# Cross attention and mixture of experts on one core: first steps laid out anew, experts a batch later, other orders in the dense step

## Chip, core and metric

One core of a Trainium2 chip. The metric is the device time of one execution in microseconds (us). The engines: TensorE (PE in the profile; its weight loads are PEld), VectorE (DVE), ScalarE (ACT), GpSimd (POOL), and SyncE (SP), which issues DMAs.

## What is computed

Eight batches of 512 tokens of 512 features. A layer norm, a cross attention of 16 heads over 64 context rows with a causal mask, a residual; then a layer norm, a router that takes the best 2 of 8 experts, these experts and one shared expert, and a residual. All in float32 accuracy.

```python
x = x + _L0_xattn_ref(_layernorm(x, axis=-1), ctx_512, Wq, Wkv_expand, Wout)
x = x + _L0_ffn_ref(_layernorm(x, axis=-1), router_w, wg, wu, wd, sg_w, sg_b, su_w, su_b, sd_w, sd_b)
# _L0_xattn_ref: q = x Wq^T, k, v = ctx Wkv^T, softmax(mask(q k^T / sqrt(32))) v, times Wout^T
# _L0_ffn_ref: top 2 of x router^T; sum over them of score * (silu(x wg) * (x wu)) wd,
#              plus the shared expert with biases
```

## The kernel before

**Numbers in two halves.** TensorE works on float16. Each float32 operand is scaled by a power of two, rounded to a high half, and the rest makes a low half; a product is three matmuls (high by high, high by low, low by high). For activations ScalarE copies the high half out of PSUM (line 698) and VectorE makes the low half (`low`, line 860). Weights are scaled by their largest magnitude: VectorE reduces them (`magnitude`, line 839), TensorE turns and spreads the maxima (`spread_magnitudes`), and `powers` with a chain of small VectorE operations makes the scales.

**Dense steps.** The tokens are 32 tiles of 128, four to a batch. `over_tiles` runs `step(b, j)` for tile = 4b + j on each engine, and each engine works on tiles of several ages in one step: tile itself (statistics and `xn1`), t1 = tile - 1 (turning `xn1`), t2 (q, scores, exponential), t3 (turning the probabilities, values), t4 (turning `attn`, projection, residual `x1`, second statistics, base sum), t5 (`xn2` and its turning), t6 (router). Steps 0 to 7 are written out, the others up to 31 run in a loop (`Fori(2, B)`), steps 32 to 37 are written out again and hold two entries of the next stage each. Each engine has its own queue and works strictly in the order written; semaphores tie the engines.

A layer norm goes through three engines: `stage_stats` and `join_stats` on VectorE (lines 924 and 929), `inv_std` on GpSimd (lines 530, 532, 536), and then the normalizing copy on ScalarE (`xn1` at line 774, `xn2` at line 749).

The orders within a step before:
- TensorE: q (t2), router (t6), turn `attn` (t4), turn probabilities (t3), turn `xn1` (t1), turn `xn2` (t5), scores (t2), projection (t4), values (t3).
- VectorE: first statistics and join (tile), `qT` low (t2), expert magnitudes, `attnT` low, `probsT` lows, `xn1T` low, row maximum and subtraction (t2), `x1` and second statistics (t4), reciprocal, second join (t4), `attn` (t3); expert scales in between at j = 1.
- ScalarE: `qT` high, logits, `xn2` (t5), `attnT`, `probsT`, `xn1T`, `xn2T`, `xn2T_f`, `xn1` (tile), one expert piece, exponential (t2), a second expert piece.
- GpSimd: `inv_std(0, tile)`, `xn2T` low (line 600), low half of the first piece (line 543), key copies at j = 1 and value copies at j = 3 (lines 568, 576), `inv_std(1, t4)`, base sum (line 620), low half of the second piece.

**Experts.** SP loads the raw weights of one expert per batch. VectorE reduces their magnitudes, which go through DRAM to all partitions and back, and `expert_scales` makes the scales. Then the weights are split in six pieces (`pieces_at`: two each at j = 2, 3 and the next j = 0): ScalarE makes the high half and a scaled copy in the one buffer `piece` (`high_piece`), GpSimd the low half from it (`low_piece`).

**Fill.** `first_weights` on VectorE reduces the context, Wk, Wv and Wq, makes their scales, splits keys, values and Wq; `first_products` on TensorE makes keys and all values; tile 0 is turned only behind that. `more_scales` in step 1 does the same for Wout, router, shared expert and bias.

After the dense steps come 32 entries of the shared expert, with the routing spread in them, and 71 entries of routed tiles with gathers and adds by DMA (`entry`).

## Time and profile before

| | us |
|---|---|
| median of 3 runs | 845.55 (842.5 to 845.84) |
| the profiled execution | 844.62 |
| its span in the trace | 842.9 |
| TensorE, VectorE busy | 787.6 (93%), 607.5 (72%) |
| ScalarE, GpSimd busy | 439.8 (52%), 428.1 (51%) |
| mean granted clock of TensorE | 0.976 of full speed |

The page gives busy shares of the whole span, which holds a fill of some 50 us, dense steps up to about 400 us, shared entries up to about 526 us and routed entries after that. TensorE's busy time counts pipelined matmuls, so it says more than the work in it. The timeline view gives start and length of each group of instructions, merged where nothing else stands between, and behind them the idle time of the engine and what ended it.

### The profile page before, as it was taken

How to read it: one execution, taken by the hardware profiler on the slowest of the kernel's cores; microseconds unless marked ns; L12 is line 12 of the kernel's file. 1: busy time of each engine (PE TensorE's matmuls, PEld its weight loads, DVE VectorE, ACT ScalarE, POOL GpSimd, SP SyncE). 2: the span in 40 equal slices, each digit the busy share in tenths (PEclk: the TensorE clock that was granted, in tenths of full speed). 3: DMA queues.
4: the chain of work that ended last, by engine and by line, in shares of the span. 5: the costliest groups of instructions: out<-in, count | busy, mean ns of one | idle time of the engine just before them, and what ended most of it. 6: DMA issues, size and time to landing. Idle time of an engine off the chain costs nothing.

```text
span 842.9 us, 22260 instructions
## 1 busy us (share of the span) xinstructions
PE 787.6 (93%) x7500; PEld 545.4 (65%) x7500; DVE 607.5 (72%) x1196; ACT 439.8 (52%) x805; POOL 428.1 (51%) x530
## 2 busy tenths in 40 slices
PE   4668999999999999989999999999999999999994
PEld 1356777878887888867787877545555555545551
DVE  3878989999999999884468877555555555555552
ACT  2366777777878787866434633333333333333330
POOL 1133876667676767744400010375555666556543
PEclk9679999999999999999999999999999999999997
DMA  8304364635363634255665564698989999889892
GB/s 313 123 27 172 115 211 127 210 125 227 108 233 112 228 106 159 89 158 191 209 211 174 184 224 144 116 165 143 155 144 136 167 143 159 152 146 154 142 146 38
DMA packets 102760, 132.39 MB, mean 157 GB/s; under 512 B 54368, under 2 KB 55392, under 8 KB 101280
## 3 DMA queue, kind: packets, MB, share of 16 engines
q1 hardware_dynamic: 86784, 95.74, 38.5%
q0 software_dynamic: 15904, 35.70, 24.5%
q8 instruction: 44, 0.72, 0.4%
q14 instruction: 28, 0.23, 0.1%
HBM read 71.61 MB, written 52.31 MB: 147 GB/s over the span
## 4 chain that ended last, share of the span: by engine, by line
PE 57%; DVE 10%; issue 6%; DMA 3%; ACT 2%; POOL 2%; SPq 1%; DVEq 0%; POOLq 0%; ACTq 0%
PE psum L1279 38%; PE psum L1327 11%; PE psum L1270 5%; DMA hidT<-xn2T_f 2%; DVE head_max L1007 1%; DVE xy L1020 1%; DVE probsT L860 1%; DVE stats L924 1%; DMA normed_turned<-xn2T 1%; PE psum L1379 1%; DVE xn1T L860 1%; ACT attnT L698 1%; ACT probsT L698 1%; POOL rstd L532 1%; DMA out<-w_q,tabs 1%
## 5 line engine op out<-in xcount | busy, mean ns | idle before, releaser
L678 POOL DMA_INDIRECT out<-w_q,tabs x71 | 112.4, 1584 | 108.6 <-DVE w_q L1259 74.5
L668 POOL DMA_INDIRECT x_in<-normed_tokens,tabs x71 | 70.2, 989 | 132.5 <-DVE tabs L1145 83.9
L1244 DVE SCALAR_TENSOR_TENSOR hid<-psum,tabs,silu_g 128x256 f32<-128x256 f32 x71 | 34.3, 484 | 110.6 <-ACT silu_g L822 109.0
L822 ACT ACTIVATE silu_g<-psum,tabs 128x256 f32<-128x256 f32 x71 | 33.6, 473 | 145.3 <-PE psum L1279 139.1
L1279 PE MATMUL psum<-exp_all,hidT 128*128 x426 | 103.5, 379 | 3.1 <-DMA hidT<-xn2T_f 3.1
L1327 PE MATMUL psum<-xn1T,w_q 128*128 128x128 f16 x1536 | 94.5, 223 | 7.3 <-DVE xn1T L860 7.3
L1279 PE MATMUL psum<-exp_all,probsT 128*128 x420 | 96.4, 379 | 0.0
L1327 PEld LDWEIGHTS psum<-xn1T,w_q 128*128 128x128 f16 x1536 | 89.7, 100 | 7.9 <-DVE xn1T L860 7.6
L1279 PE MATMUL psum<-w_o,attnT 128*128 128x512 f16 x384 | 88.1, 379 | 0.2
L1279 PEld LDWEIGHTS psum<-exp_all,hidT 128*128 128x128 f16 x426 | 41.7, 98 | 54.0 <-issue 5.3
L1259 DVE TENSOR_SCALAR w_q<-psum,y_w 128x512 f32<-128x512 f32 x71 | 53.3, 751 | 21.5 <-PE psum L1279 15.3
L1279 PEld LDWEIGHTS psum<-exp_all,probsT 128*128 128x128 f16 x420 | 41.1, 98 | 41.9
L860 DVE SCALAR_TENSOR_TENSOR probsT<-psum,probsT 128x512 f16<-128x512 f32 x99 | 65.1, 684 | 0.2 <-ACT probsT L698 0.2
L543 POOL TENSOR_TENSOR exp_all<-piece,exp_all 128x512 f32 (+1 forms) x48 | 56.1, 1169 | 14.7 <-ACT piece L698 14.5
L1279 PEld LDWEIGHTS psum<-w_o,attnT 128*128 128x128 f16 x384 | 37.4, 98 | 40.1 <-DVE attnT L985 0.8
L530 POOL TENSOR_SCALAR rstd<-moments 128x1 f32<-128x1 f32 x64 | 14.2, 222 | 95.2 <-DVE moments L929 87.8
L782 ACT ACTIVATE probs<-probs,sc 128x1024 f32<-128x1024 f32 x32 | 36.7, 1148 | 44.6 <-DVE probs L1012 44.6
L698 ACT ACTIVATE probsT<-psum 128x512 f16<-128x512 f32 x99 | 55.4, 597 | 8.3 <-PE psum L1270 8.3
L1379 PE MATMUL psum<-kv_store,qT 128*128 128x256 f16 x384 | 49.8, 277 | 4.7 <-DVE qT L860 4.7
L698 ACT ACTIVATE xn2T_f<-hid 128x256 f16<-128x256 f32 x71 | 29.6, 417 | 39.1 <-DVE hid L1244 38.0
L600 POOL TENSOR_TENSOR xn2T<-xn2T_f,xn2T 128x512 f16<-128x512 f32 x32 | 37.1, 1159 | 24.9 <-ACT xn2T_f L698 22.5
L1279 PE MATMUL psum<-exp_all,xn1T 128*128 x216 | 49.6, 379 | 0.0
(199 smaller groups left out, 1706.2 us busy)
## 6 DMA issues: line engine op xcount, KB each, us to landing
x_in<-x SPq DMA_DIRECT2D x64, 256.0 KB, 3.1
exp_all<-experts SPq DMA_DIRECT2D x8, 1536.0 KB, 8.5
out<-xy SPq DMA_DIRECT2D x32, 256.0 KB, 2.1
normed_tokens<-xn SPq DMA_DIRECT2D x32, 256.0 KB, 2.4
normed_turned<-xn2T SPq DMA_DIRECT2D x32, 256.0 KB, 2.0
w_q<-out SPq DMA_DIRECT2D x32, 256.0 KB, 3.2
out<-w_q SPq DMA_DIRECT2D x32, 256.0 KB, 2.9
probsT<-normed_turned SPq DMA_DIRECT2D x16, 256.0 KB, 3.4
```

Source lines behind the costliest of these rows:

```text
L543: pool.tensor_tensor(split_piece(e, 1, k), piece[:, :], split_piece(e, 0, k), ALU.subtract).then_inc(piece_split, 1)
L600: pool.tensor_tensor(flat(xn2T[:, 1, :, :]), xn2T_f[:, :], flat(xn2T[:, 0, :, :]), ALU.subtract).then_inc(xn2T_ready, 1)
L668: pool.indirect_dma_start(x_in[:, t % 4, :], None, xn_dram, bass.IndirectOffsetOnAxis(gather_at[:, t:t + 1], 0)).then_inc(gathered[t % 4], 16)
L678: pool.indirect_dma_start(out, bass.IndirectOffsetOnAxis(add_at[:, t:t + 1], 0), y[:, t % Y_RING, :], None, bounds_check=TOKENS - 1, oob_i ...
L698: act.activation(dst, src, ACT.Copy, scale=scale).then_inc(done, 1)
L782: act.activation(probs[:, :, :], probs[:, :, :], ACT.Exp, scale=sc[:, S_EXP:S_EXP + 1]).then_inc(probs_ready, 1)
L860: dve.scalar_tensor_tensor(dst, src, scale, high, ALU.mult, ALU.subtract).then_inc(done, 1)
L1259: dve.tensor_scalar(y[:, k % Y_RING, :], bank(DOWN_BANK[k % 2]), y_w[:, tk % 4, :], None, ALU.mult).then_inc(y_ready, 1)
L1270: last = pe.transpose(dst[:, c * P:(c + 1) * P], src[:, c * P:(c + 1) * P], ident[:, :])
L1279: last = pe.matmul(dst, lhsT(a, c), rhs(z, c), start=(c == 0 and a == z == 0), stop=(c == n - 1 and a == 1))
L1327: last = pe.matmul(dst[:, o * P:(o + 1) * P], weights(a, c, o), xT[:, z, c, :], start=(c == 0 and a == z == 0), stop=(c == C - 1 and a == 1))
L1379: last = pe.matmul(dst, qT[:, a, c, :], k_bd[:, z, c, :, :].rearrange("p h k -> p (h k)"), start=(a == z == 0 and (j != 2 or c % 2 == 0)), ...
```

## The change

It has five parts, which the diff shows by engine (cut; a line of "..." marks what is left out).

Order of the magnitudes, loops and pieces: Wout and router now belong to the first group; steps 0 to 11 are written out; pieces come a batch later.

```diff
-M_CTX, M_WK, M_WV, M_WQ, M_WO, M_GU, M_DOWN, M_BIAS, M_R = range(9)
+M_CTX, M_WK, M_WV, M_WQ, M_WO, M_R, M_GU, M_DOWN, M_BIAS = range(9)
...
-MAGS = N_MAG - M_WO
+GROUPS = ((M_CTX, M_GU), (M_GU, N_MAG))
+MAGS = M_GU
...
-    for b in range(2):
+    for b in range(3):
         for j in range(TPB):
             step(b, j)
-    with eng.Fori(2, B) as b:
+    with eng.Fori(3, B) as b:
         for j in range(TPB):
             step(b, j)
...
-    e = found(b - 2 if j == 0 else b - 1)
+    e = found(b - 3 if j == 0 else b - 2)
     return (None, ()) if e is None or j == 1 else (e, ((4, 5), None, (0, 1), (2, 3))[j])
```

SP loads expert b (before b + 1) at j = 2 (before j = 0, and expert 0 ahead of all steps), and sends the magnitudes of expert b - 1 to DRAM at j = 3 and reads those of b - 2 at the next j = 0.

```diff
-        e = found(b + 1)
-        if j == 0 and isinstance(b, int) and b == 2:
+        e = found(b)
+        if j == 0 and found(b - 2) is not None:
+            from_dram(b - 2)
+        if j == 2 and isinstance(b, int) and b == 2:
...
+            sp.wait_ge(v_split, VALUE_PARTS)
+        if j == 2 and e is not None:
+            wait(sp, expert_in, 16 * e)
             load_expert(e)
+        if j == 3 and found(b - 1) is not None:
+            to_dram(b - 1)
```

GpSimd: the low halves of Wout, router and shared weights start later and stand at the front of the step; the six pieces of the last expert come behind the dense steps.

```diff
-        if tile in (2, 3):
-            pool.wait_ge(wo_scaled, 2)
-            for k in range(2 * tile - 4, 2 * tile - 2):
+        if tile in (3, 4):
+            for k in range(2 * tile - 6, 2 * tile - 4):
+                pool.wait_ge(wo_scaled, 2 * (k + 1))
                 low_weights(w_o, wo_raw, k * PIECE, PIECE, wo_split)
         if tile == 4:
-            pool.wait_ge(wsh_scaled, 6)
+            pool.wait_ge(wsh_scaled, 2)
             low_weights(w_r, r_raw, 0, C * E, wsh_split)
-        if tile in (5, 6, 7):
-            for k in range(2 * tile - 10, 2 * tile - 8):
+        if tile in (7, 8, 9):
+            for k in range(2 * tile - 14, 2 * tile - 12):
+                pool.wait_ge(wsh_scaled, 2 * (k + 2))
                 low_weights(w_sh, sh_raw, k * PIECE, PIECE, wsh_split)
     def batch_keys(b):
...
+        if isinstance(tile, int):
+            more_weights(tile)
         if j == 3 and live(t3):
...
-                pool.wait_ge(v_split, 4)
+            if isinstance(t3, int):
+                pool.wait_ge(v_split, 2 if t3 == 0 else VALUE_PARTS)
             pool.wait_ge(ln_rstd[0], tile + 1)
             batch_values(b)
...
+    for k in range(PIECES):
+        low_piece(E - 1, k)
```

ScalarE: Wq first and in halves, values in pairs, weights in pieces over steps 2, 3 and 6 to 8, and another order of `xn2`, `xn1` and the `xn2T` copies; the last expert's pieces in shared entries 10 to 15.

```diff
+        for rows, dst, src in value_parts(0, n):
+            copy(dst, src, sc[rows, S_V:S_V + 1], v_hi)
     def first_weights():
         act.wait_ge(scales_ready, 1)
+        for half in range(2):
+            here = slice(half * C * H // 2, (half + 1) * C * H // 2)
...
+    def weight_piece(dst, raw, start, size, which, done):
+        here = slice(start, start + size)
+        copy(dst[:, 0, here], raw[:, here], inv2[:, which:which + 1], done)
+        copy(raw[:, here], raw[:, here], inv2[:, which:which + 1], done)
+    def more_weights(tile):
+        if tile in (2, 3):
+            act.wait_ge(scales_ready, 2)
+            for k in (2 * tile - 4, 2 * tile - 3):
+                weight_piece(w_o, wo_raw, k * PIECE, PIECE, M_WO, wo_scaled)
+        if tile == 3:
+            weight_piece(w_r, r_raw, 0, C * E, M_R, wsh_scaled)
+        if tile in (6, 7, 8):
+            act.wait_ge(scales_ready, 3)
+            for k in (2 * tile - 12, 2 * tile - 11):
...
             copy(logits[:, bass.ds(t6, 1), :], psum[:, 6, 0:E], sc[:, S_R:S_R + 1], logits_ready)
-        if live(t5):
-            act.wait_ge(ln_rstd[1], t5 + 1)
-            wait(act, xn2_stored[(j + 1) % 2], 16 * (TPB // 2 * b + (j - 5) // 2))
-            act.activation(xn2[:, (j + 1) % 2, 0:H], x1, ACT.Identity, bias=rstd[:, 1, 2:3],
-                           scale=rstd[:, 1, 1:2]).then_inc(xn2_ready, 1)
...
-        if live(t1):
-            act.wait_ge(xn1T_mm, t1 + 1)
-            copy(flat(xn1T[:, 0, :, :]), bank(7), X_UP, xn1T_hi)
+        if live(t1) and not (isinstance(t1, int) and t1 == 0):
+            turn_first(t1)
+        if isinstance(t2, int) and t2 == 0:
+            high_values(1)
+        if live(t5):
+            act.wait_ge(ln_rstd[1], t5 + 1)
+            wait(act, xn2_stored[(j + 1) % 2], 16 * (TPB // 2 * b + (j - 5) // 2))
+            act.activation(xn2[:, (j + 1) % 2, 0:H], x1, ACT.Identity, bias=rstd[:, 1, 2:3],
+                           scale=rstd[:, 1, 1:2]).then_inc(xn2_ready, 1)
+        if live(tile):
+            act.wait_ge(ln_rstd[0], tile + 1)
+            act.activation(xn1[:, :], x_in[:, j % 2, 0:H], ACT.Identity, bias=rstd[:, 0, 2:3],
+                           scale=rstd[:, 0, 1:2]).then_inc(xn1_ready, 1)
         if live(t5):
             act.wait_ge(xn2T_mm, t5 + 1)
             wait(act, xT_stored, 16 * t5)
...
-        if live(tile):
-            act.wait_ge(ln_rstd[0], tile + 1)
-            act.activation(xn1[:, :], x_in[:, j % 2, 0:H], ACT.Identity, bias=rstd[:, 0, 2:3],
-                           scale=rstd[:, 0, 1:2]).then_inc(xn1_ready, 1)
+        if isinstance(t2, int) and t2 == 0:
+            high_values(2)
+        if isinstance(tile, int):
+            more_weights(tile)
         if pieces:
             high_piece(e, pieces[0])
...
             act.activation(probs[:, :, :], probs[:, :, :], ACT.Exp, scale=sc[:, S_EXP:S_EXP + 1]).then_inc(probs_ready, 1)
+        if isinstance(t3, int) and t3 == 0:
+            high_values(3)
         if len(pieces) > 1:
             high_piece(e, pieces[1])
         if isinstance(b, int) and (b, j) == (0, 0):
+            turn_first(0)
             first_weights()
...
                 if HOT_AT <= n < HOT_AT + QUADS:
                     hot_tokens(n - HOT_AT)
+                if ROUTE_AT <= n < ROUTE_AT + PIECES:
+                    high_piece(E - 1, n - ROUTE_AT)
```

VectorE: all of the fill in other places, and in the step: `qT` low first, the second join (now of t5) behind it, expert magnitudes behind `xn1T` low, `attn` ahead of `x1`.

```diff
-        powers(0, M_WO, 1)
+        dve.wait_ge(wo_in, 32)
+        magnitude(M_WO, wo_raw)
+        magnitude(M_R, r_raw)
+        turn_first(0)
+        powers(1)
...
-        link(dve.tensor_scalar(col(sc, S_V), col(inv2, M_WV), col(inv2, M_CTX), KV_UP, ALU.mult, ALU.mult))
+        dve.tensor_scalar(col(sc, S_V), col(inv2, M_WV), col(inv2, M_CTX), KV_UP, ALU.mult, ALU.mult
+                          ).then_inc(scales_ready, 1)
...
+        for half in range(2):
+            here = slice(half * C * H // 2, (half + 1) * C * H // 2)
+            dve.wait_ge(wq_hi, half + 1)
+            low(w_q[:, 1, here], wq_raw[:, here], col(sc, S_TMP), w_q[:, 0, here], wq_split)
...
+    def second_magnitudes():
+        dve.wait_ge(wsh_in, 16)
         magnitude(M_GU, sh_raw[:, 0:GU])
...
         dve.wait_ge(bias_in, 32)
         magnitude(M_BIAS, sh_bias[:, :])
-        magnitude(M_R, r_raw)
-        powers(M_WO, N_MAG, 2)
-        link(dve.tensor_scalar(col(sc, S_X1), col(pow2, M_WV), col(pow2, M_CTX), 1.0 / (KV_UP * W_UP),
-                               ALU.mult, ALU.mult))
-        link(dve.tensor_scalar(col(sc, S_X1), col(sc, S_X1), col(pow2, M_WO), None, ALU.mult))
+        powers(2)
...
-        t1, t2, t3, t4 = [tile - n for n in range(1, 5)]
-        e = found(b)
-        scaled = found(b - 1) if j == 1 else None
+        t1, t2, t3, t4, t5 = [tile - n for n in range(1, 6)]
+        e = found(b - 1)
+        scaled = found(b - 2) if j == 1 else None
+        if live(t2):
+            dve.wait_ge(qT_hi, t2 + 1)
+            low(flat(qT[:, 1, :, :]), bank(5), Q_DOWN, flat(qT[:, 0, :, :]), qT_ready)
+        if live(t5):
+            join_stats(1, t5)
         if live(tile):
             dve.wait_ge(xa_loaded[j % 2], 16 * (TPB // 2 * b + j // 2 + 1))
             stage_stats(0, x_in[:, j % 2, 0:H], tile)
-        if live(tile):
-            join_stats(0, tile)
-        if live(t2):
-            dve.wait_ge(qT_hi, t2 + 1)
-            low(flat(qT[:, 1, :, :]), bank(5), Q_DOWN, flat(qT[:, 0, :, :]), qT_ready)
-        if e is not None and j in ((1, 2, 3) if isinstance(b, int) and b == 0 else (0, 2, 3)):
-            expert_magnitudes(e, max(0, j - 1))
-        if scaled is not None:
-            expert_scales(scaled, 0)
         if live(t4):
             dve.wait_ge(attnT_hi, t4 + 1)
             dve.tensor_tensor(flat(attnT[:, 1, :, :]), bank(4), flat(attnT[:, 0, :, :]),
                               ALU.subtract).then_inc(attnT_ready, 1)
+        if live(tile):
+            join_stats(0, tile)
         if scaled is not None:
...
+        if live(t1) and not (isinstance(t1, int) and t1 == 0):
+            turn_first(t1)
+        if isinstance(t2, int) and t2 == 0:
+            low_values(1)
...
-        if live(t1):
-            dve.wait_ge(xn1T_hi, t1 + 1)
-            low(flat(xn1T[:, 1, :, :]), bank(7), X_UP, flat(xn1T[:, 0, :, :]), xn1T_ready)
-        if scaled is not None:
-            expert_scales(scaled, 3)
+        if e is not None and j != 1:
+            expert_magnitudes(e, max(0, j - 1))
         entry_amid(tile, entry)
...
+        if isinstance(t2, int) and t2 == 0:
+            low_values(2)
+        if live(t3):
+            dve.wait_ge(av_mm, t3 + 1)
+            av = psum[:, 0:2, 0:4 * 2 * VW].rearrange("p n (q w) -> p n q w", w=VW)
+            dve.reciprocal(recip[:, :].rearrange("p (n q) -> p n q", n=2), av[:, :, :, HD]).then_inc(recip_ready, 1)
+        if scaled is not None:
+            expert_scales(scaled, 4)
+        if live(t3):
+            dve.wait_ge(recip_ready, t3 + 1)
+            wait(dve, attnT_mm, t3)
+            dve.tensor_tensor(attn[:, :, :].rearrange("p (n q) d -> p n q d", n=2), av[:, :, :, 0:HD],
...
-        if live(t3):
-            dve.wait_ge(av_mm, t3 + 1)
-            av = psum[:, 0:2, 0:4 * 2 * VW].rearrange("p n (q w) -> p n q w", w=VW)
-            dve.reciprocal(recip[:, :].rearrange("p (n q) -> p n q", n=2), av[:, :, :, HD]).then_inc(recip_ready, 1)
-        if live(t4):
-            join_stats(1, t4)
-        if live(t3):
-            dve.wait_ge(recip_ready, t3 + 1)
-            wait(dve, attnT_mm, t3)
-            dve.tensor_tensor(attn[:, :, :].rearrange("p (n q) d -> p n q d", n=2), av[:, :, :, 0:HD],
-                              recip[:, :].rearrange("p (n q) -> p n q", n=2)[:, :, :, None].to_broadcast(
-                                  [P, 2, NH // 2, HD]), ALU.mult).then_inc(attn_ready, 1)
         if isinstance(b, int) and (b, j) == (0, 0):
             first_weights()
         if isinstance(b, int) and (b, j) == (0, 1):
-            more_scales()
+            first_splits()
+        if isinstance(b, int) and (b, j) == (0, 3):
+            low_values(3)
+        if isinstance(b, int) and (b, j) == (1, 0):
+            second_magnitudes()
+        if isinstance(b, int) and (b, j) == (1, 1):
+            second_scales()
```

TensorE: tile 0 is turned ahead of the first products, values come in pairs, and `xn2` is turned behind the scores instead of ahead of them.

```diff
+        spread_magnitudes(1)
         pe.wait_ge(scales_ready, 1)
...
+        values(0)
+    def turn_first(tile):
+        if isinstance(tile, int) and tile == 1:
+            pe.wait_ge(v_split, 2)
+        if isinstance(tile, int) and tile == TPB + 1:
+            pe.wait_ge(scales_ready, 3)
+        pe.wait_ge(xn1_ready, tile + 1)
+        wait(pe, xn1T_ready, tile)
+        transposes(bank(7), xn1[:, :], C, xn1T_mm)
...
                 transposes(bank(n), probs_flat[:, 4 * P * n:4 * P * n + 4 * P], PAIRS // 2, probsT_mm)
-        if live(t1):
-            pe.wait_ge(xn1_ready, t1 + 1)
-            wait(pe, xn1T_ready, t1)
-            transposes(bank(7), xn1[:, :], C, xn1T_mm)
-        if live(t5):
-            pe.wait_ge(xn2_ready, t5 + 1)
-            wait(pe, logits_ready, t5)
-            transposes(bank(6), xn2[:, (j + 1) % 2, :], C, xn2T_mm)
+        if live(t1) and not (isinstance(t1, int) and t1 == 0):
+            turn_first(t1)
+        if isinstance(t2, int) and t2 == 0:
+            pe.wait_ge(k_split, 1)
+            values(1)
+            values(2)
         entry_amid(tile, entry)
         if live(t2):
...
+        if live(t5):
+            pe.wait_ge(xn2_ready, t5 + 1)
+            wait(pe, logits_ready, t5)
+            transposes(bank(6), xn2[:, (j + 1) % 2, :], C, xn2T_mm)
         if live(t4):
             pe.wait_ge(attnT_ready, t4 + 1)
             if isinstance(t4, int) and t4 == 0:
...
+            turn_first(0)
             first_products()
+        if isinstance(b, int) and (b, j) == (0, 3):
+            pe.wait_ge(v_split, 8)
+            values(3)
```

## Rows read from the trace of the kernel before

**Rows 1.** Windows: stretch, us, busy (count) of PE, PEld, DVE, ACT, POOL, clock, DMA share, GB/s.

```profile
226.00:269.00 43.00, 42.26 (x530) 34.79 (x529) 41.35 (x70) 34.59 (x61) 29.97 (x49) 1.00 0.51 174
```

**Rows 2.** Timeline of ScalarE, the copies that begin steps 10 and 33: start, length.

```profile
129.75 0.60 ACT L698 ACTIVATE qT<-psum 128x512 f16<-128x512 f32 x1 [0.86 <-PE psum L1327]
...
365.67 0.60 ACT L698 ACTIVATE qT<-psum 128x512 f16<-128x512 f32 x1 [0.29 <-PE psum L1327]
```

**Rows 3.** Timeline of all engines, 201 to 207 us, the chain of one step.

```profile
201.28 0.18 DVE L929 BATCH_NORM_AGGREGATE moments<-stats 128x2 f32<-128x6 f32 x1
...
201.69 0.22 POOL L530 TENSOR_SCALAR rstd<-moments 128x1 f32<-128x1 f32 x1 [1.17 <-DVE moments L929]
...
202.33 0.60 ACT L698 ACTIVATE qT<-psum 128x512 f16<-128x512 f32 x1 [0.18 <-PE psum L1327]
...
202.96 0.69 DVE L860 SCALAR_TENSOR_TENSOR qT<-psum,qT 128x512 f16<-128x512 f32 x1
203.00 1.28 POOL L620 TENSOR_TENSOR xy<-xy,sd_bias 128x512 f32<-128x512 f32 x1
...
204.25 1.15 POOL L543 TENSOR_TENSOR exp_all<-piece,exp_all 128x512 f32 x1
...
205.49 0.22 POOL L530 TENSOR_SCALAR rstd<-moments 128x1 f32<-128x1 f32 x1
...
205.79 0.61 ACT L698 ACTIVATE xn2T<-psum 128x512 f16<-128x512 f32 x1
...
206.26 0.62 ACT L698 ACTIVATE xn2T_f<-psum 128x512 f32<-128x512 f32 x1
...
206.57 0.27 POOL L536 TENSOR_SCALAR rstd<-moments,rstd 128x1 f32<-128x1 f32 x1 [0.21 <-POOL rstd L532]
...
206.87 0.81 ACT L774 ACTIVATE xn<-x_in,rstd 128x512 f32<-128x512 f32 x1
```

**Rows 4.** The same view, an expert piece and the exponential, 218 to 222 us.

```profile
218.87 0.75 ACT L698 ACTIVATE piece<-exp_all,esc 128x512 f32 x1
...
219.92 1.16 POOL L543 TENSOR_TENSOR exp_all<-piece,exp_all 128x512 f32 x1 [0.87 <-ACT piece L698]
...
220.43 1.15 ACT L782 ACTIVATE probs<-probs,sc 128x1024 f32<-128x1024 f32 x1 [0.81 <-DVE probs L1012]
```

**Rows 5.** The same view, TensorE's last three pieces of work of a step.

```profile
205.96 2.75 PE L1279 MATMUL psum<-w_o,attnT 128*128 128x512 f16 x12
...
208.55 0.90 PE L1398 MATMUL psum<-kv_store,probsT 128*128 128x66 f16 x24
...
209.29 2.84 PE L1327 MATMUL psum<-xn1T,w_q 128*128 128x128 f16 x48
```

**Rows 6.** Timeline of the fill; last, from the DMA issues, Wout: KB, us to landing.

```profile
5.60 0.43 SPq L453 DMA_DIRECT2D exp_all<-woT  x1
...
9.35 4.80 DVE L839 TENSOR_REDUCE mags<-exp_all 128x1 f32<-128x1024 f32 x4 [4.55 <-DMA exp_all<-wvT]
15.69 0.28 DVE L845 TENSOR_REDUCE mag_max<-psum 4x1 f32<-4x128 f32 x1 [1.54 <-PE psum L1294]
...
17.74 0.21 DVE L873 TENSOR_SCALAR sc<-inv 128x1 f32<-128x1 f32 x1
...
42.09 0.60 ACT L698 ACTIVATE qT<-psum 128x512 f16<-128x512 f32 x1 [4.61 <-PE psum L1327]
42.38 0.14 DVE L839 TENSOR_REDUCE mags<-sh_bias 128x1 f32<-128x4 f32 x1
...
47.50 0.17 DVE L920 TENSOR_SCALAR inv<-inv 128x5 f32<-128x5 f32 x1
...
exp_all<-woT SPq DMA_DIRECT2D x1, 1024.0 KB, 9.4
```

**Rows 7.** TensorE's longest wait near the loop's end, and the windows view behind it.

```profile
375.69 0.74 PE L1270 MATMUL psum<-ident,attn 128*128 128x128 f32 x4 [2.93 <-DVE attn L1036]
...
376.00:379.50 3.50, 3.50 (x23) 3.44 (x21) 1.55 (x3) 2.75 (x5) 1.61 (x3) 0.52 0.25 91
```

158 lines of the change are left out of this document (77 added, 81 removed).

## The prediction

> **What bounds the kernel now.** I read the windows first. Between 226 and 269 us, four batches of dense steps deep in the loop, TensorE is busy for 42.26 of 43.00 us and VectorE for 41.35 [rows 1]. TensorE is the bound, and VectorE stands right behind it. ScalarE has 8.4 us to spare there and GpSimd 13.0, by their busy time alone. A step is one token tile. I measure it from one `qT` copy of ScalarE to the next, and call such a start A(s), s being the step. A(10) is at 129.75 and A(33) at 365.67 [rows 2]: 23 steps in 235.9 us, 10.26 us each.
>
> Busy shares can't tell what an order of instructions costs, so next I took the timeline of one step and followed the chain through ScalarE, VectorE and GpSimd [rows 3]. Three things are to be seen. Each engine works strictly down its list. GpSimd makes four things in one unbroken row: the inverse deviation of the second layer norm, the base sum, one low half of an expert piece, the inverse deviation of the first layer norm. From its start at 201.69 to its end at 206.84 that row takes 5.15 us. And ScalarE's `xn1` starts 0.03 us after the row ends, at 206.87, when both `xn2T` copies are already behind it (205.79 and 206.26). Before the change the row starts at 201.69, which is 0.64 us ahead of A (202.33), because VectorE joins the second statistics at 201.28, at the end of the previous step. That is why the chain fits under TensorE's work.
>
> **The change part by part: the order of a dense step.** Three moves matter together.
> (a) VectorE now joins the second statistics (of tile t5) after the low half of `qT`. That low half waits for ScalarE's `qT` copy, so for A itself.
> (b) GpSimd's own order is not changed: second inverse deviation, base, second expert piece, and only then the first inverse deviation of the next step. So what (a) delays, delays the whole row.
> (c) ScalarE's `xn1`, which waits for the end of that row, now stands ahead of the two `xn2T` copies and both expert pieces, and `xn2` behind the `xn1T` copy. ScalarE is in order: behind the waiting `xn1` queue the two copies, piece, exponential, piece, and then the next step's `qT` copy, which is A(s+1).
>
> The loop from A to A, for a step with two pieces that follows one with two pieces:
> - A to the start of the `qT` low half: 202.96 - 202.33 = 0.63. That instruction lasts 0.69, its successor starts 0.03 before its end: 0.66. Join 0.18. Join end (201.46) to GpSimd's start (201.69): 0.23. Sum 1.70 [rows 3].
> - GpSimd's row 5.15 and the step to ScalarE 0.03: 6.88 [rows 3].
> - `xn1` lasts 0.81, and back-to-back ScalarE work starts about 0.1 before the end of the last: 0.71. The two copies 0.47 each (205.79 to 206.26). Now 8.53 [rows 3].
> - First piece: two copies of 0.75 [rows 4], again with 0.1 of overlap each: the second starts at 9.15, the exponential at 9.8. That one lasts 1.15, so 1.05: now 10.8 [rows 4].
> - The second piece shares one buffer with the first, so it waits until GpSimd has taken the low half of the first: the piece's second copy ends at 9.15 + 0.75 = 9.9, GpSimd starts 0.30 later (219.62 to 219.92) and takes 1.16: 11.35. Then two copies, 1.25 [rows 4].
> This makes A(s+1) = A(s) + 12.6 us. If GpSimd could take the piece at once, it would be 12.1; if the low half of `xn2T`, which stands ahead of it, held it longer, 13.0. Before the change the same step has about 10.3.
>
> VectorE and TensorE don't help: by the same counting VectorE's shifted scores are ready at about A + 8.5, before the exponential wants them (9.8), and TensorE's next q is done at A + 10.6. ScalarE stands idle for about 3 us in every step, waiting for `xn1`'s input, and that idle time was not there before.
>
> For steps without pieces another loop counts. TensorE now transposes `xn2` behind the scores. `xn2` is ready at 1.70 + 1.35 (one inverse deviation, 205.49 to 206.84) + 0.03 + 0.81 (as long as `xn1`) + 0.04 = A + 3.93 [rows 3], where TensorE is there at about A + 3.4. From there: transposes 0.47, projection 2.59 (205.96 to 208.55), values 0.74 (to 209.29), q 2.84, hop 0.04: 10.6 us [rows 5]. That is 0.3 above today's 10.26, and those steps get it.
>
> Which steps are which: pieces now run a batch later, from step 10 (b = 2, j = 2) on. From A(10) to A(33) there are 18 steps with two pieces (j = 0, 2, 3; step 32 among them) and 5 without (j = 1). In j = 2, after a step without a second piece, GpSimd's row is 1.2 shorter, but the four key copies of j = 1 keep GpSimd until about 1.2 us past the join, which comes to the same. So 18 x 12.6 + 5 x 10.6 = 279.8 us against 235.9: +43.9. VectorE's short wait between statistics and join, which goes, lies beside this loop and is worth nothing.
>
> **The fill.** Now the first magnitudes start at 9.35 and take 4.80, the powers start at 15.69, and the value scale is out at 17.95, 2.3 later [rows 6]. After, the magnitudes of Wout (2048 columns where the four had 4096 together, so 2.3 to 2.4 us) and of the router come first. Wout is issued at 5.60 and lands 9.4 us later [rows 6], at 15.0, so VectorE ends at about 17.7, turns the first tile (0.69) and starts the powers at 18.4: 2.7 later than now. From there on the fill gains: the first scales are out at 20.7, Wq's high halves on ScalarE and low halves on VectorE are done at 25.4 (they no longer stand behind keys and four values), q of tile 0 takes 5 at the low clock (2.84 at the full one [rows 5]), and A(2) comes at 30.5 against 42.09 [rows 6]: 11.6 us sooner.
> Most of this is given back. What now lies ahead of A(2) goes into steps 2 to 5, on VectorE, which has nothing to spare there: three more pairs of value lows (some 4.6 us), the gate and up magnitudes 2.3, the down magnitudes 1.2 and the second powers and scales, which take 5.3 us from 42.38 to 47.67 [rows 6]. Stepping through: A(3) 42.5, A(4) 53.1 (ScalarE: four Wout copies, the router's, exponential, value highs), A(5) 65, A(6) 81.5. Steps 6 to 8 carry the shared weights on ScalarE (11.0 each), step 9 has 10.6. A(10) comes at 125.3 against 129.75 [rows 2]: 4.4 us gained. The least I can work out is 0 (each of the value pairs waits for TensorE and ScalarE in turn), the most 8 (clock full from step 2 on).
>
> **The rest.** Expert loads, magnitudes and scales a batch later: the same 24 reductions. Those of the last expert fall into steps 32 to 37, where VectorE is half idle: nothing. Its six pieces go into six shared entries, 1.25 us each on ScalarE, where the entries last about 4.2 us and TensorE sets them: nothing, at most 3 us if each delays a silu by half a microsecond. GpSimd is idle there until the gathers. The loops start one batch later (b = 3): what the entry into the loop costs moves into the counted stretch. I bound it by nothing and by the longest wait of TensorE, 2.93 us [rows 7], and take +1. SP's `from_dram` and `to_dram` and the loads stand before later stores, but their semaphores come steps earlier: nothing. After A(33) 477 us follow as now: 0, give or take 2.
>
> **Sum**, against the profiled execution's own time, 844.62 us (span 842.9, so 1.7 around it; the median of the runs is 845.55): 844.6 + 43.9 - 4.4 + 1 = 885.1. I predict **885 us**.
>
> **The rivals.**
> 1. **ScalarE only waits elsewhere (faster).** Today ScalarE waits ahead of the exponential, for VectorE's subtraction (0.81 at 220.43 [rows 4]). If the new wait ahead of `xn1` merely takes that one's place, the steps stay with TensorE, which would even lose its idle 0.74 us of 43 [rows 1]: 844.6 - 4.4 - 4 = 836. For it speaks that ScalarE and GpSimd are far from full by busy time, and that `attn` comes earlier for TensorE. Against it: the old wait is 0.81 us, the new one 3. It decides on GpSimd's row ending by about A + 4.5, so that 5.7 us of ScalarE's list still fit. Chance 0.08.
> 2. **Only TensorE's new place for `xn2` binds.** If pieces cost nothing extra, 23 x 10.6 = 243.8, +7.9: 844.6 + 7.9 - 4.4 + 1 = 849. Chance 0.05.
> 3. **TensorE's clock falls in the long steps.** With 12.6 us for 10.1 of work, TensorE stands idle before the scores (until the `qT` low half) and before `xn2`, about 0.9 and 1.2 us, with 1.3 of work between. In the trace of before, the granted clock is 1.00 through the dense steps and falls to half for 3.4 us right after one wait of 2.93 us [rows 1, 7]. Projection and values follow without a gap, so each fall should cost 1.7 us of work, which the 2 us of slack at q hide; if it stays low longer, A comes at 14.0: 18 x 1.4 = +25, 910 us. Chance 0.07. The Trainium skill ("TensorE: Matmul & The Clock Gate", section "HAM oscillation") describes such a loop, where the waits of each pass throttle the engine anew and the price is paid in every pass; no row here shows it repeated, only the single fall.
> 4. My forecast, 0.80.
>
> **How the numbers follow.** The mechanism's own range: pieces 12.1 to 13.0 (-9, +7), fill gain 8 to 0 (-4, +4), drain and last expert -2 to +5, and part of the clock's price. I take 868 to 900; rivals 1, 2 and 3 are outside. A measurement of this kernel can tell about 0.5% from no change, 4.2 us. Faster by more than that: rival 1 (0.08) and 0.01 of rival 2, should the fill gain 8. Within: the rest of rival 2, 0.04. Slower: my forecast and rival 3, 0.87.
>
> **What would show it.** In the dense steps of the profile after: steps of 12 to 13 us in three of four, 10.6 in the fourth; ScalarE idle about 3 us before `xn1`, released by GpSimd's `rstd`; TensorE idle before the `qT`-fed scores and before `xn2`'s transposes; VectorE idle before the `qT` low half. In the fill: the first `qT` copy near 30, A(6) near 81, A(10) near 125. I am wrong if the steps stay at 10.3, if `xn1` starts within 5 us of A, or if the fill's gain at A(10) is outside 0 to 8.

## The result, and the profile after

The changed kernel takes **899.81 us** (median of 4 runs, 898.53 to 900.16) against 844.02 us of the kernel before in runs beside it (839.87 to 845.84): a ratio of 1.067, with a 95% interval of 1.062 to 1.071. The profiled execution took 900.16 us, its span is 898.1.

The forecast was 885 us, with a range of 868 to 900. The median lies 0.2 us inside its upper end and the profiled execution just outside. Beside the runs of before that were made with it, 1.5 us under the median that the forecast knew, the loss is 55.8 us where about 40 were forecast.

The page of the kernel after, the span and the busy times of the engines:

```profile
span 898.1 us, 22191 instructions
...
PE 796.3 (89%) x7500; PEld 542.2 (60%) x7500; DVE 608.0 (68%) x1206; ACT 446.6 (50%) x828; POOL 430.3 (48%) x530
```

Windows of the kernel after: 43 us of dense steps, to be laid beside [rows 1], and three stretches of the fill. Columns: stretch, length, busy us of TensorE, its weight loads, VectorE, ScalarE, GpSimd, granted clock, DMA share, GB/s.

```profile
264.00:307.00 43.00, 36.27 (x477) 29.04 (x476) 33.54 (x56) 29.05 (x49) 24.58 (x38) 1.00 0.45 146
45.00:60.00 15.00, 10.53 (x104) 8.12 (x104) 8.45 (x16) 7.79 (x16) 4.11 (x8) 0.80 0.12 36
60.70:64.00 3.30, 3.27 (x10) 1.25 (x11) 1.37 (x2) 1.15 (x1) 0.09 (x1) 0.60 0.15 57
81.00:88.10 7.10, 6.13 (x59) 5.93 (x60) 3.22 (x18) 0.01 (x1) 0.61 (x1) 0.56 0.15 48
```

In the dense steps no engine is near full any more: TensorE has 36.3 of 43 us where it had 42.3. The bound is an order, not an engine. The timeline of one step of the kernel after shows which (start, length, engine, line, work; in brackets the idle time ahead and what ended it). It answers [rows 3 to 5]; A is 257.95.

```profile
257.95 0.57 ACT L721 ACTIVATE qT<-psum 128x512 f16<-128x512 f32 x1
...
258.55 0.69 DVE L901 SCALAR_TENSOR_TENSOR qT<-psum,qT 128x512 f16<-128x512 f32 x1 [1.46 <-ACT qT L721]
...
259.16 0.17 DVE L984 BATCH_NORM_AGGREGATE moments<-stats 128x2 f32<-128x6 f32 x1
...
259.63 0.22 POOL L549 TENSOR_SCALAR rstd<-moments 128x1 f32<-128x1 f32 x1 [3.16 <-DVE moments L984]
...
260.94 1.27 POOL L642 TENSOR_TENSOR xy<-xy,sd_bias 128x512 f32<-128x512 f32 x1
...
261.98 0.66 PE L1334 MATMUL psum<-ident,xn 128*128 128x128 f32 x4 [1.16 <-ACT xn L793]
262.16 1.16 POOL L562 TENSOR_TENSOR exp_all<-piece,exp_all 128x512 f32 x1
...
264.49 0.27 POOL L555 TENSOR_SCALAR rstd<-moments,rstd 128x1 f32<-128x1 f32 x1 [0.21 <-POOL rstd L551]
...
264.79 0.81 ACT L797 ACTIVATE xn<-x_in,rstd 128x512 f32<-128x512 f32 x1 [2.87 <-POOL rstd L555]
...
268.15 1.16 POOL L562 TENSOR_TENSOR exp_all<-piece,exp_all 128x512 f32 x1 [0.23 <-issue]
...
269.63 0.72 ACT L721 ACTIVATE exp_all<-exp_all,esc  x1 [0.80 <-POOL exp_all L562]
...
270.88 0.57 ACT L721 ACTIVATE qT<-psum 128x512 f16<-128x512 f32 x1
```

GpSimd waits for VectorE's late join until A+1.68, runs its row (second inverse deviation, base sum, low half, first inverse deviation), and ScalarE's `xn1` comes at A+6.84 behind 2.87 us of idling. The next `qT` copy comes 12.93 us after this one. Over the loop the steps repeat as 10.65 (j = 1), 13.03, 12.70, 12.9 us: 49.3 us per batch where before had 40.9.

The three stretches of each kernel of this study, in us of its profiled execution; a case's last column is the median of its runs:

| kernel | A(2) | A(6) | A(10) | A(10) to A(33) | A(33) to end | median |
|---|---|---|---|---|---|---|
| before | 42.1 | 86.5 | 129.8 | 235.9 | 477.2 | 844.0 |
| after | 28.0 | 88.1 | 134.9 | 281.5 | 481.7 | 899.8 |
| k1_join_back | 28.6 | 86.6 | 129.2 | 248.6 | 480.7 | 859.7 |
| k2_inv_first | 27.4 | 86.7 | 131.4 | 259.4 | 480.2 | 877.0 |
| k3_weights_late | 27.8 | 81.7 | 130.9 | 283.6 | 480.5 | 898.6 |
| k4_orders_back | 28.6 | 81.0 | 121.2 | 234.6 | 480.5 | 838.1 |
| k5_fill_best | 29.5 | 77.6 | 118.1 | 234.5 | 482.6 | 835.2 |
| k6_before_pe | 40.5 | 84.6 | 128.0 | 234.4 | 477.2 | 841.6 |
| k7_before_join | 36.5 | 85.1 | 143.2 | 300.3 | 484.2 | 932.7 |
| k8_experts_back | 33.1 | 87.7 | 131.4 | 236.1 | 478.2 | 845.1 |
| k9_two_mended | 28.0 | 80.4 | 124.6 | 249.2 | 481.6 | 854.5 |
| k10_scalar_tensor | 27.9 | 78.9 | 120.1 | 238.2 | 485.8 | 847.3 |
| k11_best_pe | 30.0 | 78.1 | 118.6 | 231.4 | 486.2 | 837.5 |
| k12_vector_rest | 30.3 | 88.9 | 134.7 | 270.5 | 483.7 | 890.4 |

Each stretch is that of one execution, and where the code does not differ the numbers show their scatter. A(2) comes at 42.1, 40.5 and 36.5 us in before, k6 and k7, whose instructions up to there are the same; from A(2) to A(10) before and k6 agree (87.7 and 87.5). The routed entries, the same in all fourteen kernels, take 316.9 to 322.5 us from their first silu to the end. So a difference of a few us ahead of A(2) or behind A(33) can be scatter.

So the loss lies in the dense steps as forecast (+45.6), but the fill, which was to gain 4.4 us, lost 5.1, and the rest lost 4.5 (2.8 up to the first routed silu, 1.7 behind it). In the fill of the kernel after TensorE waits three times:

```profile
42.96 2.27 POOL L566 TENSOR_TENSOR w_o<-exp_all,w_o 128x512 f16<-128x512 f32 x2
...
45.94 0.64 POOL L596 COPY kv_store<-kv_store 64x512 f16<-64x512 f16 x1 [0.16 <-POOL kv_store L596]
...
46.72 1.48 PE L1472 MATMUL psum<-kv_store,probsT 128*128 128x66 f16 x24 [4.68 <-POOL kv_store L596]
...
58.31 2.27 POOL L566 TENSOR_TENSOR w_o<-exp_all,w_o 128x512 f16<-128x512 f32 x2
...
60.73 1.71 PE L1343 MATMUL psum<-w_o,attnT 128*128 128x512 f16 x5 [3.48 <-POOL w_o L566]
...
81.35 0.27 PE L1360 MATMUL psum<-ident,mags 128*3 128x128 f32 x1 [3.74 <-DVE mags L878]
...
82.75 5.30 PE L1399 MATMUL psum<-xn1T,w_q 128*128 128x128 f16 x48
...
88.09 0.60 ACT L721 ACTIVATE qT<-psum 128x512 f16<-128x512 f32 x1 [9.85 <-PE psum L1399]
```

Two of the three are waits for GpSimd, and behind each TensorE's clock is down: the values take 1.48 us where 0.90 is usual, the projection 4.44 in all (the row has its first five matmuls) where 2.75 is usual, q 5.30 where 2.84 is usual [rows 5]. The windows above have the granted clock of these stretches, 0.80, 0.60 and 0.56.

### The profile page after: what moved, and what is told of

Its sections match the earlier page's. It is cut to its first block, busy times and chain, and to the rows that moved or that the text cites. A ratio compares the mean times of both kernels' runs of the same rounds, so it can differ in the third digit from the quotient of the medians.

```text
span 898.1 us, 22191 instructions
## 1 busy us (share of the span) xinstructions
PE 796.3 (89%) x7500; PEld 542.2 (60%) x7500; DVE 608.0 (68%) x1206; ACT 446.6 (50%) x828; POOL 430.3 (48%) x530
## 4 chain that ended last, share of the span: by engine, by line
PE 45%; DMA 3%; DVE 3%; ACT 1%; issue 1%; POOL 1%; POOLq 0%; SPq 0%; ACTq 0%; DVEq 0%
PE psum L1343 33%; PE psum L1399 8%; PE psum L1334 4%; DMA hidT<-xn2T_f 2%; DMA xn1T<-normed_turned 0%; DVE hid L1298 0%; DVE w_q L1323 0%; POOL exp_all L562 0%; PE psum L1499 0%; POOL xn2T L622 0%; DVE hidT L901 0%; ACT piece L721 0%; POOL rstd L551 0%; ACT xn2T_f L721 0%; DVE kv_store L1139 0%
## 5 line engine op out<-in xcount | busy, mean ns | idle before, releaser
L1334 PE MATMUL psum<-ident,xn 128*128 128x128 f32 x256 | 40.7, 282 | 35.2 <-ACT xn L793 26.9
L901 DVE SCALAR_TENSOR_TENSOR qT<-psum,qT 128x512 f16<-128x512 f32 x50 | 34.6, 691 | 47.8 <-ACT qT L721 47.7
L797 ACT ACTIVATE xn<-x_in,rstd 128x512 f32<-128x512 f32 x32 | 26.0, 814 | 74.3 <-POOL rstd L555 74.2
L1449 PE MATMUL psum<-kv_store,qT 128*128 128x256 f16 x384 | 48.6, 273 | 14.8 <-DVE qT L901 10.2
```

The lines of the kernel that those rows point to most:

```text
L901: dve.scalar_tensor_tensor(dst, src, scale, high, ALU.mult, ALU.subtract).then_inc(done, 1)
L1334: last = pe.transpose(dst[:, c * P:(c + 1) * P], src[:, c * P:(c + 1) * P], ident[:, :])
L1449: last = pe.matmul(dst, qT[:, a, c, :], k_bd[:, z, c, :, :].rearrange("p h k -> p (h k)"), start=(a == z == 0 and (j != 2 or c % 2 == 0)), ...
```

## The experiments

**Does the late join make the long steps?** In k1_join_back VectorE joins the second statistics at the end of the step again:

```diff
-                if live(t5):
-                    join_stats(1, t5)
...
                     stage_stats(1, x1, t4)
+                if live(t4):
+                    join_stats(1, t4)
```

> The kernel after with one move taken back: VectorE joins the statistics of x1 at the end of the step that made them, not behind the next qT low half. If GpSimd's row (inv_std(1), base, low piece, inv_std(0)) makes the long steps by starting only at A+1.7, it now starts at about A-1.8, runs on to inv_std(0) at about A+3.6, and ScalarE's xn1 starts near A+4.2 and not at A+6.84; the two-piece steps fall from 12.9 to 10.7 us or less, a batch from 49.3 to 41 to 42.6 us, and the kernel takes 852 to 862 us (from 899.8). If TensorE's new place for its xn2 transposes made the long steps, they stay near 12.9 and the time within 3 us of 899.8. If ScalarE's new order made them, likewise.

859.65 us, 1.019 times before (1.014 to 1.024), and 248.6 us in the stretch: 33 of the 45.6 us are gone with this one instruction moved, and 5.7 in the fill. The time is in the expected range; a batch, at about 43.2 us, is a little over it. TensorE's and ScalarE's orders alone did not make the long steps. The timeline of k1_join_back, a step with A at 270.57:

```profile
269.45 0.18 DVE L984 BATCH_NORM_AGGREGATE moments<-stats 128x2 f32<-128x6 f32 x1 [0.15 <-DVE stats L979]
...
269.86 0.22 POOL L549 TENSOR_SCALAR rstd<-moments 128x1 f32<-128x1 f32 x1 [0.76 <-DVE moments L984]
...
274.72 0.27 POOL L555 TENSOR_SCALAR rstd<-moments,rstd 128x1 f32<-128x1 f32 x1 [0.21 <-POOL rstd L551]
...
275.02 0.81 ACT L797 ACTIVATE xn<-x_in,rstd 128x512 f32<-128x512 f32 x1 [1.07 <-POOL rstd L555]
```

The row is as long as ever (5.13 us) but starts 0.71 ahead of A; `xn1` comes at A+4.45 (expected were 1.8 ahead and A+4.2). The steps of the stretch take 10.1 to 11.7 us.

**Is it the length of the row?** k2_inv_first keeps the late join, and lets GpSimd make both inverse deviations first, the base sum and the second low half behind them:

```diff
                 if live(tile):
                     inv_std(0, tile)
+                end_of_step(b if j else b - 1, j - 1 if j else TPB - 1, tile - 1)
...
                 if live(t4):
                     inv_std(1, t4)
+
+            def end_of_step(b, j, tile):
+                t4 = tile - 4
...
                     pool.tensor_tensor(base, x1, sd_bias[:, :], ALU.add).then_inc(x1b_ready, 1)
                 if len(pieces) > 1:
                     low_piece(e, pieces[1])
```

> The kernel after with VectorE's late join kept, but GpSimd's inv_std(0) of the next tile moved ahead of the base addition and the second low piece. If it is the length of the row between the late join and inv_std(0) that makes the long steps, xn1 starts near A+5 and not A+6.84, a two-piece step falls to about 10.7 us and the kernel takes 856 to 866 us, though the late join is still there. If the late join itself (through xn2, TensorE's xn2 transposes and proj) is what costs, the long steps stay above 12 us and the time above 885.

877.0 us (ratio 1.040, 1.036 to 1.044), 259.4 us: half of the expected gain. The row's length does count: j = 2 fell from 13.0 to 10.6 us. But j = 3 only fell to 12.3 and j = 0 to 11.65. The timeline shows what the expectation had overlooked, the next thing on GpSimd's list:

```profile
327.14 1.28 POOL L647 TENSOR_TENSOR xy<-xy,sd_bias 128x512 f32<-128x512 f32 x1
...
328.38 1.15 POOL L562 TENSOR_TENSOR exp_all<-piece,exp_all 128x512 f32 x1
...
330.33 0.64 POOL L596 COPY kv_store<-kv_store 64x512 f16 x1 [0.25 <-POOL kv_store L596]
...
331.02 0.91 PE L1478 MATMUL psum<-kv_store,probsT 128*128 128x66 f16 x24 [1.04 <-POOL kv_store L596]
...
332.44 1.16 POOL L562 TENSOR_TENSOR exp_all<-piece,exp_all 128x512 f32 x1
...
333.83 0.72 ACT L727 ACTIVATE exp_all<-exp_all,esc  x1 [1.67 <-POOL exp_all L562]
```

What was moved out of `xn1`'s way now stands ahead of the value copies, and TensorE waits 1.04 us for those. What ends last is another wait behind the same list: the low half of the first piece comes only at 332.44, ScalarE waits 1.67 us for it, and the next `qT` copy follows ScalarE's second piece at 335.07, when q has been done since 334.66. In j = 0, without value copies, ScalarE waits for such low halves twice, 0.9 and 0.7 us. The work moved on GpSimd still stands in somebody's way.

**Does GpSimd's new place for the weights' low halves hold the fill?** k3_weights_late puts `more_weights` back to the end of GpSimd's step (tiles 2 and 3, 4, 6 to 8), all else as after:

```diff
-                if isinstance(tile, int):
-                    more_weights(tile)
                 if j == 3 and live(t3):
...
                 if len(pieces) > 1:
                     low_piece(e, pieces[1])
+                if isinstance(tile, int):
+                    more_weights(tile)
```

> The kernel after with only GpSimd's low halves of w_o, w_r and w_sh put back at the end of its steps (2 and 3, 4, 6 to 8). If their new place ahead of batch_values and inv_std(1) is what held TensorE in the fill (4.68 us at 46.7, 3.48 at 60.7, 2.24 at 108), steps 3 to 4, 4 to 5 and 7 to 8 shrink by about 3, 2.4 and 3 us, A(10) comes at 126 to 129 us and not at 134.9, and the kernel takes 891 to 895 us. If something else is late right behind (VectorE's chains, the slow clock), A(10) stays within 2 us of 134.9 and the time within 2 us of 899.8. Steady steps stay at 12.9.

898.56 us (1.065, 1.061 to 1.069): the time is that of the expectation's second branch, A(10) at 130.9 is in neither. Steps 3 to 4 and 4 to 5 shrank from 15.05 and 14.39 to 12.31 and 9.07 us, and A(6) came 6.4 us sooner; at A(10) 4.0 are left and at the end little. The rest went back in steps 7 and 8, which stayed long (14.59, now 14.78) and grew from 10.84 to 13.07. The timeline of GpSimd before `xn1` in step 7:

```profile
95.40 1.27 POOL L640 TENSOR_TENSOR xy<-xy,sd_bias 128x512 f32<-128x512 f32 x1
96.62 2.27 POOL L566 TENSOR_TENSOR w_sh<-exp_all,w_sh 128x512 f16<-128x512 f32 x2
98.98 0.22 POOL L549 TENSOR_SCALAR rstd<-moments 128x1 f32<-128x1 f32 x1
```

At the step's end the two halves are part of the row between the late join and `xn1`. In step 8 that makes a dose: 2.27 us more in the row, 2.23 us more in the step. In step 9 the same 2.27 us in the row cost nothing (10.57, now 10.60): ScalarE has no weight pieces behind `xn1` there and so has room. The row's length counts where ScalarE's list is full.

**All orders back.** k4_orders_back keeps the rebuilt fill and the later experts and puts the dense orders of VectorE, ScalarE and TensorE back to those of before (the three `step` functions, with `low_values` and `turn_first` at their new places). The core, VectorE's, ScalarE's, TensorE's:

```diff
-                if live(t5):
-                    join_stats(1, t5)
...
+                if live(t4):
+                    join_stats(1, t4)
...
                 if live(t5):
                     act.wait_ge(ln_rstd[1], t5 + 1)
...
                 if live(t4):
                     act.wait_ge(attnT_mm, t4 + 1)
...
                     transposes(bank(6), xn2[:, (j + 1) % 2, :], C, xn2T_mm)
                 entry_amid(tile, entry)
```

> The kernel after with all its dense step orders put back to those of the kernel before (VectorE, ScalarE, TensorE), the rebuilt fill, the value pairs and the experts a batch later kept. If the orders alone make the steady stage long, a batch takes 40.9 us again (A(10) to A(33) 236, from 281.5) and the kernel takes 843 to 855 us, the rest over 844 being the fill (A(10) at 134.9 against 129.7). If the 4.5 us behind A(33) come from the orders in the drain, the stretch from A(33) to the end is back at 477; if from the pieces of expert 7, which now lie behind A(33), it stays near 481.7. If the later experts made the steps long, a batch stays at 49.

838.07 us, 0.993 times before (0.989 to 0.997): 0.7% faster than before and 5 us better than expected, and a batch is at 40.8 us. The later experts don't lengthen the steps. A(10) comes at 121.2, 13.7 us sooner than after: in the fill too the orders cost more than the rebuilding gave. The last `x1` comes at A(33)+32.5 as before (32.2), yet 480.5 us follow A(33), 3.3 more than before: not the drain's orders, something behind them. 1.5 of the 3.3 lie ahead of the first routed silu and 1.8 in the routed entries, whose code is the same.

**The best fill.** k5_fill_best is k4 with the edit of k3.

> The kernel k4_orders_back (the fill rebuilt, the orders of before) with GpSimd's low halves of w_o, w_r and w_sh also put back at the end of its steps. In k4 TensorE still waited 3.0 us for batch_values behind w_o's low halves in step 3 and 1.6 us for w_o's last ones in step 4. If these are on the path, A(10) comes at 117 to 119.5 us (k4: 121.24) and the kernel takes 834 to 836.5 us (k4: 838.1). If VectorE's second chain and TensorE's half clock take back what is gained, as they did in part in k3_weights_late, A(10) stays within 1 us of 121.24.

835.15 us, 0.989 times before (0.982 to 0.995), A(10) at 118.1: with the early join the end of the step has room for the low halves. The part of the gain that k3 had lost again did not get lost here. The intervals of k4 and k5 overlap; that k5 is the better one rests on A(10), 3.1 us sooner, as expected. Behind A(33), where the two have the same code, k5 takes 2.1 more.

**TensorE's place for `xn2`.** k6_before_pe is before with the transposes of `xn2` behind the scores:

```diff
-                if live(t5):
-                    pe.wait_ge(xn2_ready, t5 + 1)
...
                     last.then_inc(scores_mm, 1)
+                if live(t5):
+                    pe.wait_ge(xn2_ready, t5 + 1)
+                    wait(pe, logits_ready, t5)
+                    transposes(bank(6), xn2[:, (j + 1) % 2, :], C, xn2T_mm)
```

> The kernel before with one move of the change alone: TensorE's xn2 transposes behind the scores. The prediction's second rival priced all of the change at 849 us if this alone bound, some 5 us over before. If that price is right, this kernel takes 846 to 852 us with no step at 12 to 13; if the move costs nothing while xn2 is early, it stays within 2 us of before (844). If it made the long steps, two-piece steps are over 12 us and the time over 880.

841.61 us (0.999, 0.996 to 1.002), 234.4 us in the stretch against 235.9. The move costs nothing by itself. The second rival had priced it at 7.9 us over the stretch (the 5 of the expectation have the fill's gain in them), which was too high.

**The late join in the kernel before.** k7_before_join moves VectorE's join behind the next `qT` low half and nothing else:

```diff
-                if live(t4):
-                    join_stats(1, t4)
...
                     low(flat(qT[:, 1, :, :]), bank(5), Q_DOWN, flat(qT[:, 0, :, :]), qT_ready)
+                if live(tile - 5):
+                    join_stats(1, tile - 5)
```

> The kernel before with one move alone: VectorE joins the statistics of x1 in the next step, behind its qT low half. ScalarE here still has xn2 ahead of attnT, probsT and xn1T, so it waits for inv_std(1) (A+2.8) at its head too. If the late join in front of GpSimd's row is the cause by itself, xn1 starts near A+6.9, steps with two pieces take 12 us or more and the kernel takes 880 to 905 us. If the long steps need the change's other orders with it, the time stays under 860.

932.73 us (1.107, 1.098 to 1.116): more than expected, and worse than the whole change. `xn1` starts at A+6.8 as said, but that is not where it hurts. Groups of instructions over A(10) to A(33), first of k7, then of after (busy us, mean ns, then the idle us ahead and its releaser):

```profile
L1270 PE MATMUL psum<-ident,xn 128*128 128x128 f32 x184 | 31.3, 297 | 46.0 <-ACT xn L749 46.0
...
L749 ACT ACTIVATE xn<-xy,rstd 128x512 f32<-128x512 f32 x23 | 18.7, 815 | 54.7 <-POOL rstd L536 54.7
```

```profile
L1334 PE MATMUL psum<-ident,xn 128*128 128x128 f32 x184 | 28.9, 280 | 22.1 <-ACT xn L793 22.1
...
L793 ACT ACTIVATE xn<-xy,rstd 128x512 f32<-128x512 f32 x23 | 18.7, 814 | 15.7 <-POOL rstd L555 15.7
L797 ACT ACTIVATE xn<-x_in,rstd 128x512 f32<-128x512 f32 x22 | 17.9, 814 | 57.1 <-POOL rstd L555 57.1
```

In the order of before `xn2` stands at ScalarE's head, ahead of the copies of `attnT`, `probsT` and `xn1T`, and TensorE's `xn2` transposes ahead of the scores: with the late join both wait there, ScalarE 54.7 us in 23 steps, TensorE 46.0 (in the same view of before these are 8.9 and 1.0). In the change's order the wait is before `xn1` instead. In k7 TensorE sets the step: in step 17, at the full clock, it turns `xn2` at A+3.98, and scores, projection, values and q follow without a gap until A+11.94, the step being 11.98 long.

That the stretch is 300.3 and not 281.5 us doesn't show that the change's orders soften the late join. In 11 of the 23 steps of k7 TensorE's clock falls behind this wait (last section). Ten of them are 1.0 to 1.7 us longer than the same step at the full clock, 15.3 together, and the eleventh is 2.8 longer, part of it for another wait. Without this, by estimate, 282 to 285 us would be left, about what the whole change has (281.5). So the late join has a price in either order: 46 to 49 us in the order of before, by TensorE's list, and 33 in that of the change (k1), by ScalarE's.

**Which other move costs the last 14 us** (248.6 in k1, 234.6 in k4)? k10_scalar_tensor has VectorE's order of before with ScalarE's and TensorE's of after, k12_vector_rest the counterpart, with the join early in both.

> The kernel after with VectorE's step order alone put back to that of before; ScalarE's and TensorE's orders are those of after. k1_join_back (only the join put back) takes 248.6 us from A(10) to A(33), k4_orders_back (all three orders back) 234.6: 14.0 us are VectorE's remaining moves or ScalarE's and TensorE's. If they are VectorE's, this kernel takes 234 to 238 us over the stretch and 837 to 842 in all; if ScalarE's xn2 behind the other copies makes them, 245 to 249 and 848 to 855 in all.

> The counterpart of k10_scalar_tensor: the kernel after with ScalarE's and TensorE's orders and VectorE's join put back, VectorE's remaining moves kept (qT low ahead of the statistics of x, attn ahead of x1, join of x behind attnT low, expert magnitudes behind xn1T low). If these cost the 14.0 us, A(10) to A(33) takes 244 to 249 us and the kernel 848 to 856; if they cost nothing, 234 to 238 and 837 to 842. If the two halves only cost together, both this and k10 stay under 240.

847.31 us (1.007, 1.004 to 1.009) and 890.35 us (1.057, 1.054 to 1.060). Over the stretch: 238.2 and 270.5 us. Neither expectation held fully: k10 is just above the upper end of its stretch and 5 us over its total, and k12 is far above. By k10, VectorE's other moves cost 10.4 of the 14 us (248.6 to 238.2) and the orders of ScalarE and TensorE 3.6; by k12, taking these orders back first costs 22 us. The parts don't add. With VectorE's early `x1`, ScalarE's order matters little (234.6 or 238.2). With `attn` ahead of `x1`, the second inverse deviation is late: GpSimd's base sum, which follows it, starts at A+1.83 (313.58, A 311.75) where it started at A+0.67 before [rows 3]. In the old order ScalarE waits for it at its head, and the stretch is 270.5; in the new one 248.6. That `attn` is the one of VectorE's moves that does it is read from these rows; no run moves it alone. The groups of k12_vector_rest, as above:

```profile
L782 ACT ACTIVATE xn<-xy,rstd 128x512 f32<-128x512 f32 x23 | 18.7, 814 | 34.6 <-POOL rstd L555 34.6
...
L1334 PE MATMUL psum<-ident,xn 128*128 128x128 f32 x184 | 28.9, 280 | 32.0 <-ACT xn L782 32.0
```

**Do the two losses of the fill add?** k9_two_mended is after with the edits of k1 and k3.

> The kernel after with two things taken back together: the late join (as in k1_join_back, A(10) 129.2 from 134.9) and the place of GpSimd's low halves (as in k3_weights_late, A(10) 130.9 from 134.9). If the two losses of the fill are separate, they add: A(10) at 124.5 to 126.5 us, which is what the prediction gave the whole fill (125.3), A(10) to A(33) stays at 248.6 as in k1, and the kernel takes 853 to 857 us. If both are one wait, A(10) stays near 129 and the time near 859.

854.54 us (1.014, 1.011 to 1.017), A(10) at 124.6. Late join 5.7 us, place of the low halves 4.0: together 9.7, and measured 10.3, all as expected. They are two causes.

**The experts' timing.** k8_experts_back is k4 with experts a batch earlier again (loads, magnitudes, scales and pieces; expert 7's pieces leave the entries):

```diff
-            e = found(b - 3 if j == 0 else b - 2)
+            e = found(b - 2 if j == 0 else b - 1)
...
+            load_expert(0)
...
-                e = found(b - 1)
-                scaled = found(b - 2) if j == 1 else None
+                e = found(b)
+                scaled = found(b - 1) if j == 1 else None
...
-                        if ROUTE_AT <= n < ROUTE_AT + PIECES:
-                            high_piece(E - 1, n - ROUTE_AT)
```

> The kernel k4_orders_back with the experts' magnitudes, scales and pieces a batch earlier again, as before (expert 7's pieces end in the drain and none lie among the shared entries). In k4 the stretch from A(33) to the end is 480.5 us against 477.2 before, with the same drain up to the last x1 (A(33)+32.5 against 32.2). If the six pieces of expert 7 among the shared entries make the 3.3 us, that stretch is back at 476.5 to 478; if not, it stays at 480.5. The fill gets expert 0's magnitudes back (3 of 1.21 us on VectorE): A(10) at 121 to 125 (k4: 121.24). In all 834 to 841 us.

845.07 us (1.003, 1.000 to 1.005), 4 us over the expected range. Behind A(33) 478.2 us, near the 477.2 of before: expert 7's six pieces among the shared entries make some 2.3 of the 3.3 us in k4 (2.7 less up to the first routed silu, 0.4 more behind it). But A(10) comes at 131.4 against 121.2, much later than expected. So the later experts are what the fill lives on: 10 us there for some 2 at the end. How the pieces delay an entry is to be seen in the timeline of k4_orders_back:

```profile
427.56 0.51 ACT L721 ACTIVATE hidT<-hid,sc 128x256 f16<-128x256 f32 x1 [2.52 <-DVE hid L1298]
427.97 0.71 ACT L721 ACTIVATE exp_all<-exp_all,esc 128x512 f16<-128x512 f32 x1
428.59 0.71 ACT L721 ACTIVATE piece<-exp_all,esc 128x512 f32<-128x512 f32 x1
429.31 0.81 ACT L847 ACTIVATE silu_g<-psum,sh_bias,sc 128x128 f32<-128x128 f32 x2
```

The two copies stand between `hidT` and the next silu, which starts right behind them, without a wait of its own.

**The last step.** k11_best_pe adds k6's move to k5.

> The kernel k5_fill_best (835.15 us) with TensorE's xn2 transposes behind the scores, the one move of the orders that cost nothing by itself (k6_before_pe: A(10) to A(33) 234.4 against 235.9, tail unchanged). If it keeps that 1.5 us, the kernel takes 832 to 835 us, 1.0 to 1.4% under before; if xn2 is then late in the drain (k6's last x1 at A(33)+36.1 against 32.2), it stays within 1.5 us of k5.

837.45 us (0.994, 0.991 to 0.996), 2.3 over k5 and in neither branch of the expectation. The stretch falls to 231.4, the shortest of all, but 486.2 us follow A(33), 3.6 more than in k5; k10, which also has the transposes late, has 485.8. Of the 3.6, 3.1 lie ahead of the first routed silu. In k6 the last `x1` is as late (A(33)+36.1); there the first routed silu comes 1.2 later than before, and the end does not. What differs is that expert 7's pieces lie behind the drain in k10 and k11; that this is the cause was not tried. k5_fill_best has the lowest median; its interval and that of k11 overlap, so which is the better kernel is open.

## Why the prediction was right and wrong, point by point

**Dense steps: right.** 279.8 + 1 us were forecast for A(10) to A(33), 281.5 measured, and the mechanism is the one described. The loop's terms: GpSimd's start A+1.70, measured 1.68; `xn1` A+6.88, measured 6.84; ScalarE idle about 3, measured 2.87; j = 1 steps 10.6, measured 10.65; two-piece steps 12.6, measured 12.7 to 13.2 in steps 12 to 31. The 0.3 too little is, in the step shown, in the second piece: GpSimd's low half ended at A+11.36 as worked out (11.35), but ScalarE's copy began 0.32 later, a hop the sum had left out. k1 shows the cause is the late join, k2 and k3 that the row's length counts where ScalarE's list is full. That the sum came within 0.7 us is partly luck: fifteen of the eighteen two-piece steps took 0.3 more than forecast on average, 4.5 us together, and the other three, at the start and the end of the stretch (11.6, 12.46 and 10.62), took 3.1 less.

What the trace of before couldn't tell is that 33 of the 45.6 us were the join's. Of the other 14 (k1 to k4), 10.4 go with VectorE's other moves back (k1 to k10) and 3.6 with ScalarE's and TensorE's orders back too.

**The fill: wrong, by 9.6 us at A(10)** (125.3 forecast, 134.9 measured): a loss of 5.1 us against before, where the prediction allowed a gain of 0 to 8 and called itself wrong outside that. This and the rest took the result to the edge of the range. The start was even underrated: A(2) 28.0 against 30.5, because q of tile 0 ran at the full clock, where I had taken 5 us, and A(3) 39.2 against 42.5. In k5 q of tile 0 took 4.91 and A(2) came at 29.5, so this clock differs from one execution to the next. The step of the prediction that failed is the stepping from A(3) to A(10). It counted the work that VectorE and ScalarE get and left GpSimd out, though the diff moves `more_weights` ahead of the value copies there. Measured beside forecast: step 3 to 4 15.0 for 10.6, 4 to 5 14.4 for 12, 5 to 6 19.5 for 16.5, 7 to 8 14.6 for 11; the others from step 6 on within 0.2. The last of these is the late join's, for k1 has 11.8 there and k3 still 14.8. The steps as forecast add up to 125.1, not 125.3, which changes nothing. k9, with the low halves and the join put back, has A(10) at 124.6, near the forecast, but not step by step (12.6 for 10.6 in step 3, 9.1 for 12 in step 4, 19.5 for 16.5 in step 5): for a kernel without these two the total came out, in part by errors that cancel. The late join was priced in the loop alone and not in the fill, where it costs 5.7.

In step 5 to 6 a third thing was missed: TensorE waits for VectorE's magnitudes with q queued behind (3.74 us), and then runs q at 5.30 us. k3 and k4 have the same wait (3.74 and 3.6) and take 21.4 and 16.9 us for this step. What another place for it would give was not tried.

**The rest: mis-sized.** 0, give or take 2, and at most 3 for expert 7's pieces, measured +4.5. By k8 the pieces cost some 2.3, and the "at most 3" belonged into the sum, not into "nothing". Of what is left no run shows the cause. The last `x1` in after is at A(33)+34.5 for 32.2, but how much of this reaches the routed entries differs: their first silu is at A(33)+161.9 in after, +160.9 in k9 with the same last `x1`, and +163.1 in k2 with 34.0 (before: +159.1). And 1.7 of the 4.5 us lie in the routed entries, within their scatter.

**The sum.** 885.1 + 9.6 (fill) + 0.7 (stretch) + 4.5 (rest) = 899.9, the profiled 900.2. The bounds that the prediction lists add up to 870 and 901; it took 868 to 900.

**The rivals.** ScalarE only waiting elsewhere did not happen: GpSimd's row ends at A+6.8, not by A+4.5. k1 is near that case: in the step shown the row ends at A+4.4, and the steps take 10.1 to 11.7, 10.8 on average. That only TensorE's new place binds fell with k6. The third rival, the clock, did not come in the kernel after (granted clock 1.00 in the dense steps), but it came in k7, for some 15 to 18 us, as the last section shows.

## What to carry to other kernels

Moving a tiny instruction (a join of 0.17 us) behind a wait moves everything that is queued behind its result on the next engine; follow the result through every in-order list until it meets a list that has room, and do so for each stage in which the order applies, the first steps too. Work put into a list "where the engine is idle" must be laid against what follows it there: GpSimd was half idle and still held TensorE 4.7 and 3.5 us. And parts of one change need not add: the same orders of ScalarE and TensorE brought 22 us of the stretch with one order of VectorE (k12 to k1) and cost 3.6 with the other (k4 to k10).

## What the runs showed of the hardware

TensorE's clock does not answer all waits alike. In the kernel after TensorE waits one to three times in most steps, before scores, `xn2` or values, 1.7 us at most, and the granted clock stays at 1.00, the level of 2.4 GHz, from A(10) to A(33). In k12_vector_rest it waits once in a step, 1.1 to 1.7 us before `xn2`, and stays at 1.00 too. In k7_before_join it waits once in a step at that place, for 1.8 to 2.6 us, mostly 1.93, and the clock falls behind this wait in 11 of 23 steps. Windows of k7_before_join, and two steps of its timeline, the first at the lower clock, the second at the full one:

```profile
143.00:173.00 30.00, 23.63 (x294) 19.29 (x292) 21.83 (x36) 19.93 (x35) 16.30 (x26) 1.00 0.30 81
...
263.00:293.00 30.00, 25.36 (x265) 20.14 (x266) 20.76 (x33) 20.48 (x36) 17.22 (x26) 0.86 0.50 154
```

```profile
317.13 0.66 PE L1270 MATMUL psum<-ident,xn 128*128 128x128 f32 x4 [1.93 <-ACT xn L749]
...
319.30 4.06 PE L1279 MATMUL psum<-w_o,attnT 128*128 128x512 f16 x12
...
370.52 0.66 PE L1270 MATMUL psum<-ident,xn 128*128 128x128 f32 x4 [1.93 <-ACT xn L749]
...
372.33 2.75 PE L1279 MATMUL psum<-w_o,attnT 128*128 128x512 f16 x12
```

Behind the first wait the projection takes 4.06 us where 2.75 is usual [rows 5]; behind the second, which is just as long, it takes 2.75. Over the whole stretch the clock is 0.94, and one of 30 us between 143 and 443 has 1.00, another 0.86. The Trainium skill ("TensorE: Matmul & The Clock Gate", section "HAM oscillation") describes a loop in which the waits of each pass slow the engine anew, with its price in every pass. k7 agrees in that the low clock comes back behind its own waits; it differs in that 12 of 23 passes run at full speed, and the kernel after, with as much waiting over a batch of the loop (7.9 us, and 7.6 to 8.1 in k7) but in shorter pieces, shows none of it. Most of k7's miss is this clock: the profiled execution is 24 us over the 905 expected at most, and 15 to 18 of these are the slow passes of the stretch.

In the fill of after the clock made a wait dear: q of tile 4 took 5.30 us for 2.84 right behind a wait of 3.74, so that step 5 to 6 lost 2.5 us more than the wait.
